# Three stages of an eight-stage block kernel rearranged: norm steps, key projection and gated product

**Profiler page.** How to read it: one execution, slowest core, us unless ns; L and a number is a source line. 1 busy time by engine, 2 the same in 40 slices (tenths; PEclk the granted TensorE clock), 3 DMA queues, 4 the chain that set the end, 5 groups by cost and what they waited for, 6 DMA issues and landing times.

```text
span 1543.2 us, 19686 instructions
## 1 busy us (share of the span) xinstructions
PE 1237.1 (80%) x6718; PEld 696.3 (45%) x6718; DVE 965.3 (63%) x2248; ACT 497.4 (32%) x684; POOL 326.9 (21%) x334
## 2 busy tenths in 40 slices
PE   0112999999988989995887857766898999999998
PEld 0101545454544446663655523333454545455555
DVE  7998435444526325655898869975888888822222
ACT  3245222222212223332333225542454545531110
POOL 1211000000002440002345523464343333000000
PEclk9997899999999999998899967876999999999999
DMA  9100000001100011001111000003222322000000
GB/s 314 39 14 14 1 0 0 0 0 44 56 0 21 0 28 41 0 0 28 28 27 27 1 16 7 1 25 99 83 91 78 94 77 91 31 1 14 14 14 14
DMA packets 68899, 55.29 MB, mean 36 GB/s; under 512 B 25444, under 2 KB 62180, under 8 KB 68580
## 3 DMA queue, kind: packets, MB, share of 16 engines
q1 hardware_dynamic: 68196, 54.22, 11.5%
q10 hardware_dynamic: 640, 0.26, 0.1%
HBM read 39.45 MB, written 14.68 MB: 35 GB/s over the span
## 4 chain that ended last, share of the span: by engine, by line
PE 60%; DVE 20%; issue 11%; POOL 4%; ACT 3%; DMA 2%; DVEq 1%; SPq 0%; POOLq 0%; ACTq 0%
PE banks L1087 7%; PE banks L2309 7%; PE banks L704 6%; PE banks L483 5%; PE banks L487 5%; PE banks L920 4%; PE banks L1094 4%; PE banks L912 3%; PE banks L494 3%; POOL sb_work L1527 3%; PE banks L498 3%; PE banks L2274 3%; DVE sb_xn L195 2%; DVE sb_work L380 2%; DVE sb_work L2522 1%
## 5 line engine op out<-in xcount | busy, mean ns | idle before, releaser
L2522 DVE TENSOR_REDUCE sb_work<-banks 128x2 f32<-128x512 f32 x256 | 164.7, 686 | 41.3 <-PE banks L2274 39.1
L2414 ACT ACTIVATE sb_work<-banks 128x1024 f32<-128x1024 f32 x128 | 131.0, 1024 | 123.3 <-PE banks L2295 123.3
L604 DVE TENSOR_TENSOR sb_work<-sb_work,banks 128x512 f32<-128x512 f32 x72 | 49.5, 688 | 113.2 <-ACT sb_work L571 113.2
L1527 POOL TENSOR_TENSOR sb_work<-sb_work,sb_consts 128x512 f32<-128x512 f32 x64 | 68.5, 1101 | 227.7 <-ACT sb_work L1471 207.7
L1087 PE MATMUL banks<-sb_work,sb_shelf 128*128 128x512 f32 x256 | 114.5, 592 | 0.0
L1063 POOL TENSOR_TENSOR sb_late<-sb_w2n 128x1024 f32<-128x1024 f32 x10 | 22.7, 2269 | 354.7 <-DVE sb_work L758 354.1
L571 ACT ACTIVATE sb_work<-banks 128x512 f32<-128x512 f32 x72 | 42.9, 596 | 166.4 <-PE banks L483 109.4
L704 PE MATMUL banks<-sb_work,sb_ctx_nat 128*64 128x512 f32 (+15 forms) x512 | 88.3, 503 | 7.8 <-DVE sb_work L766 7.8
L1166 DVE TENSOR_TENSOR sb_work<-sb_work,banks 128x512 f32<-128x512 f32 x32 | 22.0, 688 | 115.8 <-ACT sb_work L1152 115.8
L487 PE MATMUL banks<-sb_work,sb_shelf 128*128 128x512 f32 (+1 forms) x192 | 82.3, 612 | 10.2 <-DVE sb_work L647 8.6
L483 PE MATMUL banks<-sb_work,sb_shelf 128*128 128x512 f32 (+1 forms) x192 | 78.1, 594 | 0.0
(11 more groups left out here) (304 smaller groups left out, 2461.8 us busy)
## 6 DMA issues: line engine op xcount, KB each, us to landing
scratch<-sb_raw SPq DMA_DIRECT2D x32, 192.0 KB, 2.0
sb_raw<-scratch SPq DMA_DIRECT2D x32, 192.0 KB
sb_work<-scratch SPq DMA_DIRECT2D x32, 192.0 KB
sb_work<-ctx_t SPq DMA_DIRECT2D x16, 256.0 KB, 4.3
scratch<-sb_raw SPq DMA_DIRECT2D x32, 128.0 KB, 1.9
sb_work<-ctx_t SPq DMA_DIRECT2D x4, 512.0 KB, 3.6
sb_ctx_nat<-ctx SPq DMA_DIRECT2D x1, 2048.0 KB, 10.9
sb_raw<-wguT SPq DMA_DIRECT2D x1, 2048.0 KB, 15.3
```

What stands on the lines that cost most here:

```text
L1527: ins = nc.gpsimd.tensor_tensor(km_[:, hf, k, :, :], keys.unsqueeze(1).broadcast_to([P, 8, SEQ]), hm2.unsqueeze(2).broadcast_to([P, 8, SEQ ...
L2414: nc.scalar.activation(pt3[:, h % 2, :, :], o, ACT.Exp).then_inc(exp3, 1)
L2522: nc.vector.tensor_reduce(out=mx3[:, tc, k, 2 * hp:2 * hp + 2], in_=bank[u % 2].rearrange("p (h s) -> p h s", h=2), axis=AX, op=ALU.max).t ...
```

**Timings so far.**

| what | value |
|---|---|
| time, median of 3 | 1548.59 us (1548.51 to 1552.77) |
| profiled execution | 1545.0 us, span 1543.2 us |
| busy over the span | PE 1237.1, DVE 965.3, ACT 497.4, POOL 326.9 us |
| first 120 us | DVE busy 101.13, POOL 21.84, PE 15.36 us |
| 920 to 1000 us (stage 6) | DVE busy 73.5, PE 54.8, ACT 39.8, POOL 34.5 us; granted clock 0.80 and 0.86 |
| GpSimd's three stage-1 products, 4 rounds | mean 2169, 2163 and 2345 ns; the first starts at 33.8 us, the last round at 135.4 us |
| GpSimd's product in stage 6 (L1931) | 32 times, mean 1284 ns |

**Computes.**

```python
# stage 1: a decaying scan over time (w, u per channel), v = ctx
def step(carry, kv_t):
    p, q, o = carry
    kt, vt = kv_t
    no = jnp.maximum(o, u + kt)
    A, E = jnp.exp(o - no), jnp.exp(u + kt - no)
    y = (A * p + E * vt) / (A * q + E)
    no2 = jnp.maximum(w + o, kt)
    A2, E2 = jnp.exp(w + o - no2), jnp.exp(kt - no2)
    return ((A2 * p + E2 * vt, A2 * q + E2, no2), y)
# stage 5: cross attention, 16 heads; integer-quantised q and output projections
q = _w8a8_linear(x, wq, bq); k = cond @ wk.T + bk; v = cond @ wv.T + bv
attn = softmax(q k^T / sqrt(16) + mask); out = _w8a8_linear(attn v, wo, bo)
# stage 6: integer activations, ternary weights, hidden width 1024
gate = jax.nn.silu(bit_linear(x, gate_w, gate_b))
val = bit_linear(x, val_w, val_b)
return bit_linear(gate * val, out_w, out_b)
# each stage: x = x + tanh(g) * stage(layernorm(x))
```

**Change tried.** Stage 1: `apply_statistics` of the next block moves from behind the denominator to the head of the block; the norm's statistics and steps 0 to 6 move into the block before, with statistics and steps 0 to 6 of block 1 ahead of the first block; ScalarE makes `e_new` first and by itself. Stage 5: the keys get their own copy of the context (`ctk`), are projected in two halves, one before the last tile's transposes and one between the queries' transposes and their projection, and into other banks; the queries' transposes come before the output projection; ScalarE turns the query integers before it copies the keys. Stage 6: the value bias is added by one more TensorE matmul per piece, as the gate's was; VectorE multiplies scaled value (from PSUM) by Silu's result, and GpSimd's product is gone; the norm's steps stand one at a time between larger operations.

```diff
-                for col, pair in enumerate((((a_new, -1.0), (e_new, 1.0)), ((a_old, -1.0), (e_old, 1.0)))):
+                def weights(pair, col):
                     for buf, sign in pair:
                         for c in range(KC):
                             ins = nc.scalar.activation(buf[:, c, :], gap[:, c, :], ACT.Relu, scale=sign,
@@ -298,8 +298,12 @@
                     for buf, sign in pair:
                         nc.scalar.activation(buf, buf, ACT.Exp, scale=-1.0).then_inc(wkv_exp, 1)
 
+                weights(((e_new, 1.0),), 0)
+                weights(((a_new, -1.0),), 0)
+                weights(((a_old, -1.0), (e_old, 1.0)), 1)
+
             with act.Fori(0, BLOCKS - 1) as b:
-                link.enter(b, 2)
+                link.enter(b, 3)
...
+                now = 0 if last else 1
                 dve.wait_ge(wkv_turned, b + 1)
                 link.hold()
                 apply_statistics((b + 1) % BLOCKS)
+                dve.wait_ge(wkv_exp, 4 * b + 1)
+                dve.wait_ge(vT_in, 16 * b + 16)
+
+                link.mark(nc.vector.tensor_tensor(o_sh[:, :, 1:BTOK + 1], e_new, vT, ALU.mult))
+                if not last:
+                    link.mark(tile_statistics((b + 2) % BLOCKS))
+                dve.wait_ge(wkv_exp, 4 * b + 2)
+                for c in range(KC):
+                    if c == 0:
+                        link.hold(now)
+                    link.mark(nc.vector.tensor_tensor_scan(p_sh[:, c, 1:BTOK + 1], a_new[:, c, :],
+                                                           o_sh[:, c, 1:BTOK + 1], 0.0, ALU.mult, ALU.add))
+                    if not last:
+                        norm_step(link, 2 * c, 1)
+                    link.mark(nc.vector.tensor_tensor_scan(q_sh[:, c, 1:BTOK + 1], a_new[:, c, :], e_new[:, c, :],
+                                                           0.0, ALU.mult, ALU.add))
+                    if not last:
+                        norm_step(link, 2 * c + 1, 1)
+                dve.wait_ge(wkv_exp, 4 * b + 4)
+                link.hold(now)
+                link.mark(nc.vector.tensor_tensor(gap, a_old, q_sh[:, :, 0:BTOK], ALU.mult))
+                if not last:
+                    norm_step(link, 4, 1)
+                link.hold(now)
+                nc.vector.tensor_tensor(gap, gap, e_old, ALU.add).then_inc(den_ready, 1)
+                if not last:
+                    norm_step(link, 5)
...
+                    norm_step(link, 6)
                     dve.wait_ge(y_ready, b + 1)
-                    gaps(b + 1, (b + 2) % BLOCKS)
+                    gaps(b + 1, True)
...
+            link.mark(tile_statistics(1))
+            for i in range(7):
+                norm_step(link, i)
+            gaps(0, True)
...
+            def load_for_keys(b):
+                sp.dma_start(ctk, a["ctx_t"].rearrange("(c p) n -> p c n", p=P)[:, :, bass.ds(b * BTOK, BTOK)]
+                             ).then_inc(a2_in, 16)
...
                 values(b, 0)
                 pe.wait_ge(qT2_ready, b + 1)
+                scores(b, 0)
                 pe.wait_ge(x_done, updated(ph, b))
-                scores(b, 0)
                 for t in range(BT):
                     if t + 1 < BT:
                         scores(b, t + 1)
+                    elif not last:
+                        pe.wait_ge(sc_read, BT * b + 3)
+                        keys(b + 1, 0)
                     turn_weights(b, t)
                     if t + 1 < BT:
                         values(b, t + 1)
                     weigh(b, t)
                 if not last:
-                    keys(b + 1)
                     query_ints(b + 1)
+                    keys(b + 1, 1)
+                    queries(b + 1)
                 pe.wait_ge(o_int_ready, b + 1)
                 turn_ints(o_int, 6).then_inc(o_int_turned, 1)
                 if not last:
-                    queries(b + 1)
+                    turn_queries(b + 1)
                 pe.wait_ge(o_intT_ready, b + 1)
-                by_weights(o_intT, woT2, 1).then_inc(out2_done, 1)
-                if not last:
-                    turn_queries(b + 1)
-
-            keys(0)
+                by_weights(o_intT, woT2, OUT2_BANKS).then_inc(out2_done, 1)
+
+            keys(0, 0)
+            keys(0, 1)
...
                 if not last:
+                    query_ints(b + 1)
                     keys(b + 1)
-                    query_ints(b + 1)
...
-                for done in (b_silu, bv_ready):
-                    if n >= 3:
-                        pe.wait_ge(done, 8 * b + n - 2)
-                    elif b > 0:
-                        pe.wait_ge(done, 8 * (b - 1) + (7, 8, 6)[n])
+                if n >= 3:
+                    pe.wait_ge(bh_ready, 8 * b + n - 2)
+                elif b > 0:
+                    pe.wait_ge(bh_ready, 8 * (b - 1) + (7, 8, 6)[n])
                 for k in range(2):
                     for c in range(KC):
                         nc.tensor.matmul(bank[2 * (n % 3) + k], b_intT[:, c, t * P:(t + 1) * P],
-                                         gwT[:, k, c, f * 512:(f + 1) * 512], start=c == 0, stop=k == 1 and c == KC - 1)
+                                         gwT[:, k, c, f * 512:(f + 1) * 512], start=c == 0, stop=False)
                 if n == 0:
                     pe.wait_ge(b_intT_ready, 2 * b + 2)
-                nc.tensor.matmul(bank[2 * (n % 3)], r_rows[:, t * P:(t + 1) * P],
-                                 b_rows[:, f * 512:(f + 1) * 512], start=False, stop=True).then_inc(b_gv, 1)
+                for k in range(2):
+                    ins = nc.tensor.matmul(bank[2 * (n % 3) + k], r_rows[:, t * P:(t + 1) * P],
+                                           b_rows[:, k, f * 512:(f + 1) * 512], start=False, stop=True)
+                    if k == 0:
+                        ins.then_inc(b_gv, 1)
+                ins.then_inc(b_value, 1)
...
-            def product(b, t, f):
-                g = BT * b + t
-                if f == 0 and g >= 2:
-                    pool.wait_ge(bh_int_ready, g - 1)
-                pool.wait_ge(b_silu, 2 * g + f + 1)
-                pool.wait_ge(bv_ready, 2 * g + f + 1)
-                nc.gpsimd.tensor_tensor(bh[:, t % 2, f * 512:(f + 1) * 512], bg[:, f, :], bv[:, f, :],
-                                        ALU.mult).then_inc(bh_ready, 1)
-
             def add_bias(b):
+                pool.wait_ge(bh_ready, 8 * b + 4)
...
-            def value(b, t, f):
-                n = 8 * b + 2 * t + f
-                if n >= 2:
-                    dve.wait_ge(bh_ready, n - 1)
-                dve.wait_ge(b_gv, n + 1)
+            def gated(b, t, f):
+                n, g = 8 * b + 2 * t + f, BT * b + t
+                if f == 0 and g >= 2:
+                    dve.wait_ge(bh_int_ready, g - 1)
+                dve.wait_ge(b_silu, n + 1)
+                dve.wait_ge(b_value, n + 1)
                 nc.vector.scalar_tensor_tensor(
-                    out=bv[:, f, :], in0=bank[2 * ((2 * t + f) % 3) + 1], scalar=tok_scale[:, b % 2, 1, t:t + 1],
-                    in1=vb_b[:, f * 512:(f + 1) * 512], op0=ALU.mult, op1=ALU.add).then_inc(bv_ready, 1)
+                    out=bh[:, t % 2, f * 512:(f + 1) * 512], in0=bank[2 * ((2 * t + f) % 3) + 1],
+                    scalar=tok_scale[:, b % 2, 1, t:t + 1], in1=bg[:, f, :],
+                    op0=ALU.mult, op1=ALU.mult).then_inc(bh_ready, 1)
...
                 after = (b + 1) % BLOCKS
                 if b > 0:
                     finish(b - 1, 0)
-                    value(b - 1, 3, 0)
-                    value(b - 1, 3, 1)
+                    gated(b - 1, 3, 0)
+                    gated(b - 1, 3, 1)
                 link.mark(tile_statistics(after))
                 if b > 0:
                     to_ints(b - 1, 2)
-                    norm_step(link, 0)
-                value(b, 0, 0)
+                norm_step(link, 0)
+                gated(b, 0, 0)
+                norm_step(link, 1)
                 if b > 0:
-                    norm_step(link, 1)
                     measure(b - 1, 3)
-                    norm_step(link, 2)
-                value(b, 0, 1)
+                norm_step(link, 2)
+                gated(b, 0, 1)
+                norm_step(link, 3)
+                measure(b, 0)
+                norm_step(link, 4)
                 if b > 0:
-                    norm_step(link, 3)
                     to_ints(b - 1, 3)
-                    norm_step(link, 4)
+                    norm_step(link, 5)
                     finish(b - 1, 1)
                 else:
-                    for i in range(5):
-                        norm_step(link, i)
-                norm_step(link, 5)
-                value(b, 1, 0)
+                    norm_step(link, 5)
                 norm_step(link, 6)
-                value(b, 1, 1)
+                gated(b, 1, 0)
                 norm_step(link, 7)
-                measure(b, 0)
+                gated(b, 1, 1)
                 norm_step(link, 8)
```

(118 more changed lines are left out.)

1 line of the change is left out of this document (removed).

**Forecast.** VectorE was taken to bound the kernel in two of the three changed stages, a block-boundary wait to cost in the third. Stages 1, 5 and 6: 1548.6 - 32 - 8 - 10 = 1499 us, range 1484 to 1517 us.

**Effect.** Run time went down by 3.4%.

| | before | after |
|---|---|---|
| time, median | 1549.36 us (1548.51 to 1552.77, 4 runs) | 1498.46 us (1495.19 to 1499.28, 4 runs) |
| profiled span | 1543.2 us | 1497.5 us |
| busy over the span | PE 1237.1, DVE 965.3, POOL 326.9 us | PE 1241.9, DVE 928.7, POOL 287.0 us |

The ratio after to before is 0.9664, 95% interval 0.9642 to 0.9685: 50.9 us less by the medians.

The account below looks back on a forecast made before the run.

Parts of the forecast that it names:

- Stage 1, forecast 32 us less: Stage 1: norm operations moved to the block's head escape GpSimd and fill the ScalarE wait; 32 us less.
- 27.6 us for the held operations: Stage 1: four subtract-and-scale operations held up by GpSimd; moving them takes 6.9 us from each of 4 blocks.
- 7 us for the rest of the wait for ScalarE: Stage 1: the remaining 1.8 us wait goes too, with `e_new` first and the next statistics filling it; 7 us in all.
- The norm steps ahead of the first block: Stage 1: statistics and seven steps ahead of block 0 give some 2.5 us back.
- Stage 5, forecast 8 us less: Stage 5: keys moved in halves shorten VectorE's wait for the queries' projection by 2.7 us at three boundaries; 8 us.
- Stage 6, forecast 13 us less of which 10 were kept: Stage 6: 13 us and some smaller stretched steps, kept as 10 us because of the Silu wait and 32 more matmuls.
- 6.2 us for the wait for GpSimd's product: Stage 6: VectorE's wait of 6.2 us for GpSimd's product goes.
- 7 us for the 128x4 step: Stage 6: a step taking 1855 ns beside GpSimd falls to some 0.15 us; 7 us in all.
- The forecast slower case: Stages 6 and 1: Silu tie loses over 1.5 us at each of 32 products, reciprocal stretched; about 1560 us, chance 0.02.
- Its other half: Stage 1, in the slower case: the reciprocal beside GpSimd stretched by as much as the norm's operations were.

**Why the prediction was right in the sum, and where its terms were off.**

The main cause: in the kernel before, GpSimd held VectorE up. In stage 1 the four subtract-and-scale operations of the norm took 6.90 us in each of the four blocks beside three GpSimd products, and 1.37 us where the change puts them. With only one wait added to the old kernel, so that GpSimd starts behind them, they took 1.38 us in the old place and the kernel took 1528.8 us instead of 1549.2: 20.4 of the 50.9 us gained. The rest of stage 1's change, which fills VectorE's wait for ScalarE, brings that stage alone to 34.6 us less; the changes of stage 5 and stage 6, each made alone, gave 4.6 and 5.9 us.

The Trainium skill, page "SBUF — State Buffer", section "Who interferes with whom", says that a VectorE instruction in a 2-port mode, such as `tensor_scalar` may enter, contends with GpSimd, that one with two SBUF inputs contends with a GpSimd instruction that reads SBUF, that one with at most one SBUF input outside those modes does not, and that in the 2-port case the later one blocks fully instead of running slower. This case's traces agree: three of the four `tensor_scalar` operations ended 0.15 us after one of GpSimd's products and the other, which began between two products, took 0.40 us; a 128x4 step with both inputs in SBUF ended at 954.90 us with GpSimd's add at 954.88; and the reciprocal, with one input, took 6.54 us alone and 6.55 beside GpSimd. In which mode the `tensor_scalar` operations ran no run here shows.

Step by step:

- Stage 1, forecast 32 us less: right. With that part of the change alone the kernel took 1514.7 us, 34.6 less. The terms: 27.6 us for the held operations (with only the wait for GpSimd's side added it was 20.4, since the operations still cost 1.4 us a block there and the multiply behind the reciprocal waited 0.5), 7 us for the rest of the wait for ScalarE. That making `e_new` first takes that rest was shown: with ScalarE's old order put back in the changed kernel the wait was 2.08 us a block, and stage 1 ended 7.6 us later. The norm steps ahead of the first block were forecast to cost 2.5 us; the first scan started at 17.97 instead of 16.34 us, 1.6 us.
- Stage 5, forecast 8 us less for the wait for the queries' projection at three block boundaries: that wait went as forecast, from 8.5 to 0.6 us, but the sum left out two things. The wait for the scores at the same boundaries fell too (over the stage from 13.5 to 9.3 us), and the output projection now stands behind the queries' transposes, so VectorE's wait for it grew from 4.1 to 10.3 us. Alone the part gained 4.6 us.
- Stage 6, forecast 13 us less of which 10 were kept, 6.2 us for the wait for GpSimd's product and 7 us for the 128x4 step: the first of these failed. That wait went, and so did the 6.0 us for the value matmul, but VectorE then waited 14.0 us for Silu, and its idle time stayed (20.6 and 20.9 us). What was gained was busy time, 115.0 to 100.4 us: the 128x4 step from 7.4 to 0.6 us in all, as forecast, the integer conversions from 13.2 to 11.1, and other small steps. With 32 GpSimd multiplies that nobody waits for put back into the changed kernel, busy time rose again to 110.2 us. The 128x4 step had met GpSimd's add of the output bias, which the change keeps, and not the product: its 7 us come from the new order, and it took 232 ns with the multiplies put back. Alone the part gained 5.9 us in time, less than its 9.0 us in the profile.
- The forecast slower case had VectorE tied to Silu. The tie was there and took back the 12 us of waits that went, at 14.0 / 32 = 0.44 us a product and not the 1.5 us that the case needed. The case was also added up too low: 32 times 1.5 and 4 times 5.5 us are 70 us on 1499, 1569 us and not 1560. Its other half did not come: the reciprocal was not stretched.

The sum, 1499 against 1498.5 us, is nearer than its terms, and that is in part luck: 2.6 us too little in stage 1, and 3.4 and 4.1 too much in stages 5 and 6 against the runs of each part alone. Those add to 45.1 us, and the whole gave 50.9. Each single ratio is known to 2.6 to 5.7 us, so whether the parts help each other stays open. In the profiles before and after, counted from one stage's last update of x to the next one's, stage 1 took 34.1 us less, stage 5 5.4 us and stage 6 14.3 us, and the stages that nobody changed took some 8 us more. Stage 6's larger share there goes with the mean granted clock: the changed stage took 121.3 us at 0.85 in the whole change, 124.5 us at 0.82 in the same kernel with one order in stage 1 put back, and 126.6 us at 0.77 with stage 6 changed alone. What set the clock in each wasn't settled by a run.

**What to carry to other kernels.**

When an operation on VectorE takes several times what the same shape takes elsewhere in the trace, look at what GpSimd runs at that time before looking at the operation: the profile books holding as busy time, and the held operations looked at here ended within 0.15 us of one of GpSimd's. Here a reciprocal and a reduction with one input in SBUF passed beside GpSimd's work unchanged; `tensor_scalar` over 128x256 and small steps with two inputs did not, and belong elsewhere. One wait on GpSimd's side can be enough. When work moves from GpSimd to VectorE, count the new wait in program order (here for Silu) and not only the wait that goes.

**What the runs showed of the hardware that was not expected.**

- The holding costs a tiny step as much as a large one: 128x4 elements took 1855 ns in the mean beside GpSimd's 2.35 us add and 152 ns without, and a 128x256 operation 2.17 us beside a GpSimd product of 2.17 us and 0.40 us between two.
- GpSimd hardly pays: its second product of stage 1 took 2.16 us with VectorE's `tensor_scalar` operations beside it and 2.00 us with the reciprocal beside it, the first and third 2.17 and 2.34 us either way.
- From stage 1's last multiply to GpSimd's first product of stage 5, a stretch that is nearly all stages 2 to 4, which no run changed, the eight profiles took between 569.2 and 578.1 us, with no tie to what was changed ahead of it: 569.2 and 577.8 us in the profiles before and after. The total of a single profile does not show a gain of under 9 us; the spans of the changed stages do.
